# Attention probabilities transposed in 32x32 blocks by VectorE and reassembled through device memory, instead of by TensorE

## The edit

The transposes on TensorE and the two PSUM banks they used are gone. After `scale`, VectorE transposes the 896 columns of a unit's probabilities in 32x32 blocks (`turn`). A DMA a unit stores the result to device memory in runs of 896 bytes, and four DMAs a pair of units bring it back, 32 partitions each, in runs of 1792 bytes, so that the keys of a block lie on the 128 partitions. ScalarE copies it to the high part from SBUF (`p_split`), VectorE makes the low part of two of the seven blocks and GpSimd that of five. The product with the values is made in one step, seven steps after the first scores of the pair. Work at the end of the stage is placed anew (`POOL_END`, `late_loads`).

```diff
-            def transposes(t):
-                pe.wait_ge(s["scaled"], t + 1)
-                for i in range(NT - 1):
-                    last = pe.matmul(psum[:, TA + i // 4, (i % 4) * P:(i % 4 + 1) * P].bitcast(R),
-                                     probs_r[:, t % BLK_Q, i * P:(i + 1) * P],
-                                     ident_r[:], start=True, stop=True, is_transpose=True)
...
+            def turn(t):
+                dve.wait_ge(s["scaled"], t + 1)
+                if t >= 2:
+                    dve.wait_ge(s[f"stored{t % 2}"], 16 * (t // 2))
+                src = probs[:, t % BLK_Q, :].rearrange("p (i q n) -> p i q n", q=GQ, n=QR)
+                dve.transpose(turned[:, t % 2].rearrange("p q i n -> p i q n"), src).then_inc(s["turned"], 1)
...
+            def store(t):
+                c, u = divmod(t, 2)
+                sp.wait_ge(s["turned"], t + 1)
+                dst = probs_dram[c % RING].rearrange("p (q t m) -> p q t m", q=GQ, t=2)[:, :, u, :]
+                sp.dma_start(dst, turned[:, u].rearrange("p q i n -> p q (i n)")).then_inc(s[f"stored{u}"], 16)
+
+            def move(c):
+                for u in range(2):
+                    sp.wait_ge(s[f"stored{u}"], 16 * (c + 1))
+                need(sp, "pv_done", c - 1)
+                src = probs_dram[c % RING].rearrange("(h k) (q m) -> q k h m", k=QR, q=GQ)
+                for q in range(GQ):
+                    sp.dma_start(pT_lo[QR * q:QR * q + QR, c % 2].rearrange("p h t i n -> p h (t i n)").bitcast(F), src[q])\
+                        .then_inc(s[f"moved{c % 2}"], 16)
...
-            def t_hi(t):
-                for k in range(2):
-                    act.activation(pT_hi[...], psum[:, TA + k, 0:n * P]..., ACT.Copy)
+            def p_split(c):
+                act.wait_ge(s[f"moved{c % 2}"], 16 * GQ * (c // 2 + 1))
+                need(act, "pv_done", c)
+                for blocks in (slice(0, LO_DVE), slice(LO_DVE, BLOCKS)):
+                    act.activation(pT_hi[:, :, :, blocks, :]..., pT_lo[:, c % 2, :, :, blocks, :]..., ACT.Copy)\
+                        .then_inc(s["pT_hi_done"], 1)
...
-            def t_lo(t):
-                for k in range(2):
-                    dve.tensor_tensor(pT_lo[dst], psum[:, TA + k, 0:n * P]..., pT_hi[dst].bitcast(F), ALU.subtract)
+            def pT_rest(c):      # VectorE, blocks 0 and 1
+                dve.wait_ge(s["pT_hi_done"], 2 * c + 1)
+                dve.tensor_tensor(rows, rows.bitcast(F), pT_hi[:, :, :, 0:LO_DVE, :]..., ALU.subtract)
+            def pT_lo_rest(c):   # GpSimd, blocks 2 to 6
+                pool.wait_ge(s["pT_hi_done"], 2 * c + 2)
+                pool.tensor_tensor(rows, rows.bitcast(F), pT_hi[:, :, :, LO_DVE:, :]..., ALU.subtract)
...
+                for i in range(BLOCKS):
+                    if i == 0:
+                        pe.wait_ge(s["pT_lo_done"], c + 1)
+                    if i == LO_DVE:
+                        pe.wait_ge(s["pT_lo_rest_done"], c + 1)
```

More of the change, by code:

```diff
@@ L33 @@
 TG = S // QR
+BLOCKS = NT - 1
+LO_DVE = 2
+RING = 4
 NS, NC, NU = KV0 * TG, KV0 * TG // 2, KV0 * NT
@@ L76, in build @@
         mask_k = sbuf(ctx, "mask_k", [P, 2, QR], BF)
-        zero = sbuf(ctx, "zero", [P, 1])
+        few = sbuf(ctx, "few", [P, 8])
+        zero, bu1_c, wu2_c, row64, scal_b = (few[:, at:at + w] for at, w in ((0, 1), (1, 1), (2, 1), (3, 1), (4, 4)))
         mask_q = sbuf(ctx, "mask_q", [P, 512], BF)
[L79 to L82, removed]
         minus_half = sbuf(ctx, "minus_half", [P, NT])
@@ L86, in build @@
         half_norm = sbuf(ctx, "half_norm", [P, NBATCH * NT])
-        cs1 = sbuf(ctx, "cs1", [P, NT, 2 * D1])
         stat = sbuf(ctx, "stat", [P, 3, 4])
@@ L98, in build @@
         acc = sbuf(ctx, "acc", [P, NT, E])
+        cs1 = sbuf(ctx, "cs1", [P, NT, 2 * D1])
         st1 = sbuf(ctx, "st1", [P, NT, 6])
@@ L103, in build @@
         g0_dram = nc.dram_tensor("g0_scratch", [S, E], F, kind="Internal").ap()
+        probs_dram = nc.dram_tensor("probs_scratch", [RING, P, GQ * 2 * BLOCKS * QR], F, kind="Internal").ap()
         weff_dram = nc.dram_tensor("weff_scratch", [P, EC * E], F, kind="Internal").ap()
@@ L170, in build @@
                 auxvu = sbuf(pha, "auxvu", [P, E])
-                above = sbuf(pha, "above", [P, 1648])
+                above = sbuf(pha, "above", [P, 1648 + 244])
                 xn = sbuf(pha, "xn", [P, NT, E])
@@ L176, in build @@
             with phb:
-                same_words = ExitStack()
-                with same_words:
-                    probs_r = sbuf(same_words, "probs_r", [P, BLK_Q, KEYS], R)
                 probs = sbuf(phb, "probs", [P, BLK_Q, KEYS])
-                pT_hi = sbuf(phb, "pT_hi", [P, 2, NT - 1, CQ], R)
-                pT_lo = sbuf(phb, "pT_lo", [P, 2, NT - 1, CQ], R)
-                above_pT = sbuf(phb, "above_pT", [P, 12])
+                turned = sbuf(phb, "turned", [P, 2, GQ, BLOCKS, QR])
+                pT_hi = sbuf(phb, "pT_hi", [P, GQ, 2, BLOCKS, QR], R)
+                pT_lo = sbuf(phb, "pT_lo", [P, 2, GQ, 2, BLOCKS, QR], R)
                 oT_hi = sbuf(phb, "oT_hi", [P, GQ * P], R)
@@ L212, in build @@
             gx_own = sbuf(phd, "gx_own", [P, OT, E])
[L213 to L216, removed]
+            under_gx = sbuf(phd, "under_gx", [P, 3 * E])
             gx = sbuf(phd, "gx", [P, NT, E])
@@ L223, in build @@
             v_st = sbuf(phd, "v_st", [P, NT, KV1, VS])
+            kT1 = sbuf(phd, "kT1", [P, 3, S], R)
+            rc1 = sbuf(phd, "rc1", [P, OT, GQ])
+            nm1 = sbuf(phd, "nm1", [P, 2, 12])
             q_st = sbuf(phd, "q_st", [P, OT, KV1, GQ, HS], R)
@@ L309, in build @@
             "scaled",
-            "t_full",
-            "t_hi_done",
-            "t_evac",
+            "turned",
+            "stored0",
+            "stored1",
+            "moved0",
+            "moved1",
+            "pT_hi_done",
+            "pT_lo_done",
+            "pT_lo_rest_done",
             "pv_done",
@@ L420, in item_list @@
                 if g + 1 < KV0:
-                    out.append((t + 5, "k", g + 1, 0))
-                out += [(t + 6, "o", g, 0), (t + 6, "o", g, 1), (t + 7, "o", g, 2), (t + 8, "o", g, 3)]
+                    out.append((t + 6, "k", g + 1, 0))
+                out += [(t + 7, "o", g, 0), (t + 7, "o", g, 1), (t + 8, "o", g, 2), (t + 9, "o", g, 3)]
                 if g + 1 < KV0:
@@ L452, in build, with pair_at @@
         V_FILLS = NT // 2
+        V_STEP = 5
         def v_step(t):
[L456 to L461, removed]
+            return t // TG // 2 if t < NS and t % (2 * TG) == V_STEP else None
+        OUT_STEP = 11
+        MOVE, SPLIT, PV_STEP = 4, 6, 7
+        def pair_at(t, late):
+            c, odd = divmod(t - late, 2)
+            return c if not odd and 0 <= c < NC else None
@@ L463, in by_head @@
         def by_head(o, c):
-            return o[:].rearrange("p (j t n) -> p t j n", j=GQ, n=QR)[:, 2 * (c % 2):2 * (c % 2) + 2, :, :]
+            return o[:].rearrange("p (j t n) -> p j t n", j=GQ, n=QR)[:, :, 2 * (c % 2):2 * (c % 2) + 2, :]
         def by_unit(c):
-            return psum[:, 6, CQ * (c % 2):CQ * (c % 2) + CQ].rearrange("p (t j n) -> p t j n", t=2, j=GQ)
+            return psum[:, 6, CQ * (c % 2):CQ * (c % 2) + CQ].rearrange("p (j t n) -> p j t n", t=2, j=GQ)
         def oproj_at(t):
-            for u in range(max(0, (t - 10) // GQ - 1), min(NU, (t - 6) // GQ + 1)):
-                if t == 4 * u + (9 if 4 * u + 10 in LUMP_AT else 10):
-                    return u
@@ L476, in oproj_at @@
-            return None
-        LAST = GQ * (NU - 1) + 10
-        W1_STEP = (W1N + E) // 2
-        STATS_AT = {NS - 12: 0, NS - 11: 1, NS - 10: 2, NS - 7: 3, NS - 4: 4, NS: 5, NS + 4: 6}
-        XN_AT = {NS: (0, 1), NS + 1: (2, 3), NS + 2: (4,), NS + 4: (5,), NS + 5: (6,)}
+            u, late = divmod(t - OUT_STEP, GQ)
+            return u if not late and 0 <= u < NU else None
+        LAST = GQ * (NU - 1) + OUT_STEP
+        W1_STEP = (W1N + E) // 2
+        LATE_LOADS = NS - 18
+        STATS_AT = {NS - 10: 0, NS - 9: 1, NS - 7: 2, NS - 6: 3, NS - 2: 4, NS + 1: 5, NS + 5: 6}
@@ L483, in build @@
+        POOL_END = {NS - 11: (("x", 0), ("x", 1)), NS - 9: (("x", 2), ("w", 0)), NS - 8: (("w", 1),),
+                    NS - 7: (("x", 3), ("w", 2)), NS - 6: (("w", 3),), NS - 5: (("rstd", (0, 4)), ("w", 4)),
+                    NS - 3: (("x", 4), ("w", 5)), NS - 1: (("w", 6), ("w", 7)), NS: (("x", 5),),
+                    NS + 1: (("rstd", (4, 6)),), NS + 4: (("x", 6),), NS + 5: (("rstd", (6, 7)),)}
+        XN_AT = {NS: (0, 1), NS + 1: (2, 3), NS + 2: (4,), NS + 4: (5,), NS + 6: (6,)}
         PROJ_AT = {NS + 1: (("T", 0), ("T", 1)), NS + 2: (("T", 2), ("kv", 0)), NS + 3: (("T", 3), ("kv", 1)),
@@ L487, in build @@
         FFN_BANKS = (4, 5)
-        assert LAST == NS + 6
+        assert LAST == NS + 7
         KM, QM, PV1, TR = 0, 4, 6, 7
@@ L620, in _, with late_loads @@
             loaded = PRE_ITEMS + 2
```

(128 more changed lines are left out.)

## The computation

```python
scores = jnp.einsum('bhqd,bhkd->bhqk', q, k) / jnp.sqrt(jnp.asarray(D, q.dtype))
band = jnp.abs(i - j) < WINDOW            # WINDOW = 128
scores = jnp.where(band[None, None], -jnp.inf, scores)
attn = jax.nn.softmax(scores, axis=-1)
out = jnp.einsum('bhqk,bhkd->bhqd', attn, v)
out = out.transpose(0, 2, 1, 3).reshape(B, S, H * D)
return out @ Wo.T
```

## The kernel as it stood

| what | value |
|---|---|
| time, median of 3 runs | 1419.68 us (1418.38 to 1419.85) |
| profiled execution | 1419.58 us, span of its slowest core 1417.8 us |
| PE / PEld busy | 1373.7 us (97%) / 1209.0 us (85%) |
| ACT busy | 1014.9 us (72%) |
| DVE busy | 915.6 us (65%) |
| POOL busy | 575.9 us (41%) |
| mean granted TensorE clock | 0.995 to 0.998 on the 8 cores |
| the chain that ended last | PE 85%, issue 5%, DVE 4%, POOL 2%, DMA 2% |
| transposes on PE (L1008) | 1792, in 183.2 us |
| DMA queue q1 | 34352 packets, 62.89 MB, 16.0% of 16 engines' span |
| DMA over the span | 65.21 MB, mean 46 GB/s |

### One profiled run, no edit

The page is one execution under the profiler, slowest core; times in us unless marked ns, Lnnn a source line. Parts: engine busy times, 40 slices in busy tenths (PEclk is TensorE's granted clock), DMA queues, the critical chain, the costliest instruction groups (busy, mean ns, idle before and its releaser), DMA issues.

```text
span 1417.8 us, 25079 instructions; the slowest of 8 cores (1413.4 to 1417.8 us)
## 1 busy us (share of the span) xinstructions
PE 1373.7 (97%) x9352; PEld 1209.0 (85%) x9352; DVE 915.6 (65%) x1973; ACT 1014.9 (72%) x1887; POOL 575.9 (41%) x482
## 2 busy tenths in 40 slices
PE   4989999999999999999999999999999999999997
PEld 3668899889899898899999998898998999989664
DVE  5975666656646666556655666666466666787785
ACT  2556777877767777777767778777677778774573
POOL 2745442544326422643443425443254324454221
PEclk9999999999999999999999999999999999999999
DMA  8251100111102100210111101111021002500000
GB/s 266 71 141 53 46 23 16 53 39 37 31 16 61 46 16 20 63 44 18 31 53 44 25 16 52 39 38 30 16 61 46 16 17 67 156 1 25 31 2 16
DMA packets 35051, 65.21 MB, mean 46 GB/s; under 512 B 5618, under 2 KB 6132, under 8 KB 34548
## 3 DMA queue, kind: packets, MB, share of 16 engines
q1 hardware_dynamic: 34352, 62.89, 16.0%
q10 hardware_dynamic: 580, 0.72, 0.2%
HBM read 38.43 MB, written 3.67 MB: 30 GB/s over the span
## 4 chain that ended last, share of the span: by engine, by line
PE 85%; issue 5%; DVE 4%; POOL 2%; DMA 2%; ACT 1%; DVEq 1%; POOLq 0%; SPq 0%; ACTq 0%
PE psum L366 26%; PE psum L368 24%; PE psum L367 24%; PE psum L1008 10%; POOL qT L825 1%; DMA swp<-raw 1%; DMA xn<-in_x 1%; PE psum L1227 0%; DVE xn L1751 0%; DVE xn L1757 0%; POOL rstd L682 0%; DVE pT_lo L1775 0%; ACT pT_hi L1430 0%; DVE stat L1745 0%; PE psum L1064 0%
## 5 line engine op out<-in xcount | busy, mean ns | idle before, releaser
L1775 DVE TENSOR_TENSOR pT_lo<-psum,pT_hi 128x512 fp32r<-128x512 f32 (+1 forms) x512 | 295.7, 619 | 239.2 <-ACT pT_hi L1430 232.3
L1423 ACT ACTIVATE probs<-probs,stat 128x800 f32<-128x800 f32 (+3 forms) x256 | 249.9, 976 | 107.9 <-DVE stat L1767 107.4
L1745 DVE TENSOR_REDUCE stat<-psum 128x1 f32<-128x800 f32 (+3 forms) x256 | 257.0, 1004 | 8.8
L1430 ACT ACTIVATE pT_hi<-psum 128x512 fp32r<-128x512 f32 (+1 forms) x512 | 250.0, 543 | 13.8 <-PE psum L1008 12.5
L1407 ACT ACTIVATE probs<-psum,stat 128x800 f32<-128x800 f32 (+3 forms) x256 | 241.5, 943 | 21.8 <-DVE stat L1745 19.5
L366 PE MATMUL psum<-pT_hi,v_lo 128*128 128x256 f32 x896 | 251.6, 281 | 5.0 <-issue 5.0
L368 PE MATMUL psum<-pT_hi,v_hi 128*128 128x256 f32 x896 | 251.6, 281 | 0.0
L367 PE MATMUL psum<-pT_lo,v_hi 128*128 128x256 f32 x896 | 250.5, 280 | 0.0
L713 POOL TENSOR_TENSOR qT_lo<-q_f,qT_hi 128x512 fp32r<-128x512 f32 x64 | 83.0, 1296 | 398.2 <-ACT qT_hi L1328 398.2
L366 PE MATMUL psum<-kT_hi,qT_lo 128*128 128x512 f32 (+4 forms) x512 | 195.5, 382 | 0.1
L1008 PEld LDWEIGHTS psum<-ident_r,probs_r 128*128 128x128 f32 x1792 | 174.4, 140 | 12.3 <-issue 2.5
(11 more groups left out here) (230 smaller groups left out, 2692.1 us busy)
## 6 DMA issues: line engine op xcount, KB each, us to landing
swp<-raw SPq DMA_DIRECT2D x160, 128.0 KB, 2.4
w_st<-in_wq SPq DMA_DIRECT2D x32, 256.0 KB, 2.7
w_st<-in_wo SPq DMA_DIRECT2D x32, 256.0 KB, 2.7
xn<-in_x SPq DMA_DIRECT2D x2, 1024.0 KB, 11.9
w_st<-in_wk SPq DMA_DIRECT2D x8, 256.0 KB, 2.6
pr_x<-in_x SPq DMA_DIRECT2D x1, 2048.0 KB, 21.5
w_st<-in_wv SPq DMA_DIRECT2D x8, 256.0 KB, 2.6
g_scratch<-xn SPq DMA_DIRECT2D x1, 2048.0 KB, 10.1
```

The source lines that it names most:

```text
L1423: act.activation(row, row, ACT.Copy, scale=stat[:, 2, t % 4:t % 4 + 1]).then_inc(s["scaled"], 1)
L1430: act.activation(pT_hi[:, (t // 2) % 2, 4 * k:4 * k + n, (t % 2) * P:(t % 2 + 1) * P], psum[:, TA + k, 0:n * P].rearrange("p (k n) -> p k ...
L1745: dve.tensor_reduce(stat[:, 0, t % 4:t % 4 + 1], row, AX.X, ALU.max, negate=True)\
L1775: dve.tensor_tensor(pT_lo[dst], psum[:, TA + k, 0:n * P].rearrange("p (k n) -> p k n", k=n), pT_hi[dst].bitcast(F), ALU.subtract).then_inc ...
```

## Timing with the edit

| | before | after |
|---|---|---|
| time, median | 1419.56 us (1418.38 to 1419.85, 4 runs) | 2037.62 us (2005.28 to 2049.89, 4 runs) |
| profiled execution | 1419.58 us | 2027.27 us, span 2025.5 us |
| granted clock of the 8 cores, profiled execution | 0.995 to 0.998 | 0.794 to 0.858 |

The ratio is 1.42 (95% interval 1.407 to 1.434): 42% slower, where 5% faster was forecast.

A forecast was written before the change was run, and what follows sets the result against it. TensorE was taken to bound the kernel: 1420 us less 138 gives about 1282. DMA at 4.4 us a unit takes back half, so 1343 us, plus about 5 at the stage end: 1348 us, range 1288 to 1480.

The forecast's parts named there:

- TensorE bounds the kernel before, and the transposes are worth 0.54 us a unit: Middle stretches: TensorE busy 198.5 and 200.0 of 200 us; removing seven transposes saves 0.54 us a unit, 138 us.
- if nothing else gives way: Whole kernel: the full 138 us saving from the transposes is kept, giving about 1282 us, 4.17 us a unit.
- the new pace is the largest load among the engines and the DMA: Per unit: DMA's 4.4 us sets the pace, above TensorE 4.17, GpSimd 3.6, ScalarE 3.5 and VectorE 2.9 us.
- DMA is the new limit: Stores and loads of the probabilities: about 65 ns per 896-byte packet, 4.4 us a unit, taking back half the gain.
- GpSimd's five blocks, 3.2 us a pair: GpSimd's low part: 1280 elements a pair, 1.6 us a unit on top of 2.0, so 3.6 of 4.17 us.
- The clock stays full: TensorE after the change: 4.17 us a unit, with the full granted clock seen before carried over.
- The way to the other side: DMA: 85 ns per 896-byte packet, 5.0 us a unit, swaps and loads queue, about 1500 us; slower overall had chance 0.34.

## Afterwards

### Why the prediction was wrong

The main cause of the 2027 us is a ring of waits from one product with the values to the next, through four engines that each work in order. ScalarE's copy of a pair's high part stood in its queue behind the exponential of the same step; that exponential needs scores which TensorE makes only after the product of the pair before; and behind the copy stood a GpSimd subtraction of 2.93 us that the next product needs. A round took about 13.8 us for a pair of units, where TensorE has about 2 x 4.2 us of work at full clock. GpSimd's other work, ahead of the subtraction in its queue, lengthened some rounds. Moving only the three split steps (ScalarE's copy, VectorE's and GpSimd's subtractions) earlier in their queues, with the same work, took the time to 1799.3 us; moving ScalarE's copy alone, to 1883.7 us. Shrinking GpSimd's operation alone took it to 1663.9 us, 363 us less for 338 us of its own time. Taking all the new DMA traffic away left it at 2020.0 us.

Point by point:

- **TensorE bounds the kernel before, and the transposes are worth 0.54 us a unit.** Right as far as it goes. In the kernel with the three steps moved earlier, the stores and loads left out and GpSimd's subtraction nearly left out, TensorE was busy (188.5 + 185.6) / 86 = 4.35 us a unit at a clock of 0.96 to 0.98, before 400 / 86 = 4.65 at 1.00; scaled to full clock that is about 4.2 us, near the 4.65 - 0.54 = 4.11 expected. But no run reached the 1282 us of "if nothing else gives way": the best took 1395.8 us with most of the replacement left out.
- **The step that failed: the new pace is the largest load among the engines and the DMA.** The forecast added up each engine's busy time a unit (ScalarE 3.5, VectorE 2.9, GpSimd 3.6 us) and took the largest, the DMA's 4.4 us, as the pace. It noted that GpSimd works in order and did not follow what that order did: no sum was made of the path from one product to the next. The loads came out near the forecast: from 600 to 1400 us a unit cost ScalarE 3.5, VectorE 3.2, GpSimd 3.4 us and the DMA 0.63 x 6.9 = 4.3 us. The pace was 6.9 us, which none of them explains. The path does. In one round of 15.0 us it was 2.96 us from the start of GpSimd's subtraction to TensorE's last five blocks, 3.37 us for these at half clock, 3.26 us for a projection, 1.29 us for scores, 1.35 us for mask and maximum, 0.92 us for the exponential and 1.86 us for the copy, up to the next subtraction.
- **DMA is the new limit.** Wrong as a limit, right as a size. The new packets took (0.571 x 16 x 2025.5 - 0.160 x 16 x 1417.8) us / (243248 - 34352) = 71 ns each, 3.6 us a unit over 16 engines, where 3.7 had been put down for them. Yet with none of them the time was 0.4% lower. They matter only behind the ring: with the three steps moved earlier, taking them away gave 288 us.
- **GpSimd's five blocks, 3.2 us a pair.** It measured 2.93 us, and its busy share was 47%. The prediction weighed it as a load. It was a link: TensorE waited 140.0 of 800 us for it directly.
- **The clock stays full.** This was taken for granted, as 4.17 us is TensorE's unit at full clock. From 600 to 1000 us a unit took 400 / 59 = 6.78 us, 2.13 more than before. TensorE was idle for (400 - 299.2) / 59 = 1.71 us of it. Its busy time was 299.2 / 59 = 5.07 us instead of 4.11, so about 0.9 us (0.96, or 0.87 against the 4.2 us above) come from the lower clock. The missing transposes give back 0.54. The kernels in which TensorE waited clearly less had a higher clock, without any other change to its work, and leaving out the DMA traffic did not raise it; so the clock goes with the idle time. It does not go with it alone: from 600 to 800 us one core of the kernel after was granted 0.72 and another 0.85, with TensorE idle for 49 and 54 us. What sets these two apart stays open; their spans are 2025.5 and 1997.2 us.
- **The way to the other side.** It was to be DMA packets of 85 ns, at 1500 us. They took less than that, and the time came out 500 us higher, by another way. The range, 1288 to 1480 us, ended below even this 1500 us, and it had no case for a ring of waits.

The Trainium skill, page "TensorE: Matmul & The Clock Gate", Part 1, says that "the default state is throttled, and activity releases the throttle". The trace agrees: in one round of the kernel after the granted clock stood at 1.00 while TensorE had just run without a gap, went to 0.50 in the stretch from 1102 us, behind waits from 1098 to 1103.8 us, and was back at 1.00 from 1110 us.

What stays open is why the last kernel, with the three steps moved earlier, no stores or loads and GpSimd's subtraction nearly left out, still left TensorE idle for 6% of the middle stretches. ScalarE was busy 150 of 200 us there, and VectorE and ScalarE together have 30% of the chain that ended last; no run changed their queues further. The change also cut the buffers of the high parts from two to one, so ScalarE cannot copy a pair before the product of the pair before is done, in whatever order its queue stands. A second buffer was not tried, so what this costs is not shown.

### What to carry to other kernels

When work is moved off the bounding engine onto several others, add up not only each engine's load but the longest closed path from one use of the result to the next, with every instruction that stands ahead of it in an in-order queue; the pace is at least the larger of the two. Here the loads said 4.4 us a unit, and the path took 6.9. Where that path leaves the matmul engine waiting, look at its clock too: here a wait of 1.7 us a unit came with about 0.9 us more from the lower clock, inside the same path. And place the split or copy that frees the next product as early in its queue as its data allow: the order alone was worth 228 us here.

### What the runs showed of the hardware that was not expected

- The product of 256 columns took 0.28 us before and, at half clock, 0.41 us in the kernel after. Reading its moving operand in runs of 32 elements cost next to nothing: 283 ns in the kernel with the highest clock of the experiments (0.96 to 0.98), against 279 ns for contiguous columns before.
- VectorE's transpose of 128x896 fp32 elements in 32x32 blocks took 1.11 us in every kernel, close to its maximum over as many columns (1.09 us).
- VectorE and GpSimd hold each other up when both subtract or add out of SBUF. The timeline of the kernel with the splits moved earlier and no stores or loads (1510.86 us) shows it: GpSimd's 128x512 operation takes 1.29 us where it starts first, and 2.03 us where it starts inside VectorE's low part of the keys, which itself takes 2.08 us here and 1.05 us at its shortest between 600 and 1200 us.

```profile
712.42 1.29 POOL L740 TENSOR_TENSOR swp<-swp,sinT 128x512 f32<-128x512 f32 x1 [1.55 <-DMA swp<-raw]
712.57 2.08 DVE L1649 TENSOR_TENSOR kT_lo<-k_f,kT_hi 128x896 fp32r<-128x896 f32 x1
713.79 2.03 POOL L742 TENSOR_TENSOR q_f<-q_f,swp 128x512 f32<-128x512 f32 x1
```

The Trainium skill, page "SBUF — State Buffer", section "SBUF: two separate sides", describes the pair of ports that VectorE and GpSimd share as an exclusive lock, held for a whole instruction, on which the other one fully blocks. The trace agrees for the second GpSimd operation: it ends at 713.79 + 2.03 = 715.82 us, 1.2 us after VectorE's, which is about the 1.29 us that it takes without a wait.
